# A graph layer on one core: eleven dense blocks instead of ten, scores summed on ScalarE, half-width marks

**Profile.** The page is one execution under the profiler, slowest core; times in us unless marked ns, Lnnn a source line. Parts: engine busy times, 40 slices in busy tenths (PEclk is TensorE's granted clock), DMA queues, the critical chain, the costliest instruction groups (busy, mean ns, idle before and its releaser), DMA issues.

```text
span 1460.9 us, 32082 instructions
## 1 busy us (share of the span) xinstructions
PE 1040.9 (71%) x9726; PEld 797.2 (55%) x9727; DVE 1040.6 (71%) x4361; ACT 461.2 (32%) x1302; POOL 785.0 (54%) x915
## 2 busy tenths in 40 slices
PE   2577666588899989426677677777877767777780
PEld 1466656467788878314555454555555545555550
DVE  7998888777878886316666666666675756666677
ACT  1235555501100122203333233333333333333346
POOL 6980000364466595766565656666656565655512
PEclk9859999889999999656876787867676778676775
DMA  2000000000000011335454454545454444544411
GB/s 79 1 0 0 0 0 0 1 1 2 3 2 3 7 46 50 94 118 147 144 147 132 140 147 136 145 144 153 135 144 141 134 142 141 143 141 137 139 41 46
DMA packets 76283, 121.35 MB, mean 83 GB/s; under 512 B 19642, under 2 KB 38894, under 8 KB 76142
## 3 DMA queue, kind: packets, MB, share of 16 engines
q0 software_dynamic: 23808, 65.04, 15.8%
q1 hardware_dynamic: 52334, 54.59, 12.7%
HBM read 112.79 MB, written 6.78 MB: 82 GB/s over the span
## 4 chain that ended last, share of the span: by engine, by line
DVE 41%; PE 25%; another core or an unknown queue 15%; issue 13%; POOL 2%; DVEq 2%; ACT 1%; POOLq 0%; ACTq 0%
PE bank L1743 8%; DVE t L1348 7%; DVE PQ L1415 6%; DVE stage L1007 5%; DVE region L1398 4%; PE bank L1633 4%; PE bank L1708 2%; DVE region L1431 2%; PE bank L1635 2%; DVE aggT L1007 2%; PE bank L1779 1%; PE bank L1840 1%; PE bank L1827 1%; DVE stage L1164 1%
## 5 line engine op out<-in xcount | busy, mean ns | idle before, releaser
L911 POOL DMA_INDIRECT region<-src_split,region x496 | 478.5, 965 | 311.6 <-remote 148.0
L1348 DVE SCALAR_TENSOR_TENSOR t<-bank,vec 128x128 f32<-128x128 f32 x496 | 114.1, 285 | 218.5 <-remote 200.1
L1743 PE MATMUL bank<-U,region 128*128 128x256 f16 (+1 forms) x1875 | 237.4, 280 | 4.9 <-DVE U L1147 3.8
L1818 PE MATMUL bank<-xs,region 128*128 128x128 f16 x520 | 126.1, 260 | 115.0 <-DVE PQ L1415 61.6
L1743 PEld LDWEIGHTS bank<-U,region 128*128 128x128 fp8e4 x1875 | 185.2, 100 | 37.4 <-DVE U L1147 4.4
L2065 ACT CAST region<-bank 128x512 f16<-128x512 f32 x260 | 140.1, 580 | 95.1 <-remote 58.5
L1963 ACT CAST region<-bank 128x500 f32 x202 | 119.9, 593 | 126.4 <-PE bank L1635 107.1
L2054 ACT ACTIVATE ws<-zs,b2s 128x4 f32<-128x4 f32 x124 | 36.9, 297 | 349.7 <-DVE t L1348 275.1
L1633 PE MATMUL bank<-stage 128*128 128x175 f16 x544 | 102.9, 272 | 59.4 <-DVE stage L1007 39.1
L1820 PE MATMUL bank<-region 128*128 128x128 f16 x520 | 130.7, 267 | 14.0 <-issue 13.7
L1840 PE MATMUL bank<-region 128*128 128x256 f16 x520 | 120.5, 360 | 24.8 <-issue 22.9
(11 more groups left out here) (271 smaller groups left out, 2333.4 us busy)
## 6 DMA issues: line engine op xcount, KB each, us to landing
region<-slot_rows SPq DMA_DIRECT2D x130, 256.0 KB
region<-src_split,region POOLq DMA_INDIRECT x496
region<-in_dst_dram SPq DMA_DIRECT2D x124, 64.0 KB
region<-tgt_split SPq DMA_DIRECT2D x124, 16.0 KB
src_split<-U SPq DMA_DIRECT2D x25, 64.0 KB, 1.5
src_split<-xs SPq DMA_DIRECT2D x25, 64.0 KB, 1.5
tgt_split<-q SPq DMA_DIRECT2D x25, 64.0 KB, 1.6
out_dram<-region SPq DMA_DIRECT2D x5, 256.0 KB, 2.3
```

The costliest lines, as they stand in the source:

```text
L911: nc.gpsimd.indirect_dma_start(out=G[:, p * TPS + i, :], out_offset=None, in_=src_split, in_offset=bass.IndirectOffsetOnAxis(ap=listed[n % ...
L1348: z = nc.vector.scalar_tensor_tensor(out=spare[i][:, :], in0=bank[q % 2][:, i * P:(i + 1) * P], scalar=0.0, in1=vec[:, W2, :], op0=ALU.max ...
L1743: z = nc.tensor.matmul(bank[2 * (k % 2) + p][:, 0:width], count[:, h, b * P:(b + 1) * P], U[k % 2][:, h, 0:width], start=h == 0, stop=h == ...
L1818: nc.tensor.matmul(to, here, p_table[:, h, 0:D], start=True, stop=False)
```

**Starting point.**

- median of 3 runs: 1461.11 us (1456.78 to 1462.63)
- profiled execution: 1462.64 us, span 1460.9 us
- busy in the span: PE 1040.9 us (71%), DVE 1040.6 (71%), POOL 785.0 (54%), ACT 461.2 (32%)
- 100 us from 1000 us on: PE 75.83, DVE 66.55, POOL 59.61, ACT 33.68; granted clock 0.72
- the chain of waits, whole span: DVE 41%, PE 25%, unknown releaser 15%, issue 13%
- GpSimd gathers: 496, first at 607.7 us

**Task.**

```python
# x: (3125, 128); src, dst: (103125,) sorted by dst, self loops included
x = layernorm(x + propagate(x, W))      # three hops over the edges, then a 128x128 product
def edge_attention(x):
    h = relu(concat([x[src], x[tgt]], 1) @ W1 + b1)        # per edge, 128 wide
    w = sigmoid(h @ W2 + b2)[:, 0]                         # one weight per edge
    agg = segment_sum(w[:, None] * x[src], tgt)
    return layernorm(x + agg) * gamma + beta
x = layernorm(x + edge_attention(x))
```

**Modification.** Eleven blocks are dense instead of ten, so the units rise from 130 to 143, the batches fall from 124 to 116, and the steps rise from 135 to 148. On DVE the four scoring instructions of a unit, each with an accumulator, become one over 512 columns that writes `max(x, 0) * W2` to a tile `terms`; ACT sums each 128 columns with four Identity activations that have an accumulator output, and then takes the sigmoids. `hot` is made for half as many columns (the marks were made twice over, and are now read twice by `weigh_pair`). The sort of the dense edges gets 22 halves instead of 20 and runs one half further ahead on GpSimd; the clearing of `aggT` moves behind GpSimd's last table row.

```diff
--- before.py
+++ after.py
@@ -48,9 +48,9 @@
     DEEP = 3
 
 
-    POOLED = 31
+    POOLED = 29
     BATCHES_POOLED = POOLED * BPS
-    FIRST_BLOCK = 15
+    FIRST_BLOCK = 14
     DENSE = NB - FIRST_BLOCK
     LISTS = 4
     HD = P // 2
@@ -146,11 +146,12 @@
         reused = taken[0]
         turned_hot = [carve(region, taken, [8 * P], f16) for _ in range(2)]
         slots_here = [carve(region, taken, [8 * P], f16) for _ in range(3)]
-        hot = [carve(region, taken, [2, P, 2], f16) for _ in range(2)]
+        hot = [carve(region, taken, [2, HD, 2], f16) for _ in range(2)]
+        hot_weights = [carve(region, taken, [4, HD, 2], f16) for _ in range(2)]
         hot_end = taken[0]
-        hot_weights = [carve(region, taken, [4, HD, 2], f16) for _ in range(2)]
         y_rows = [carve(region, taken, [2, 4 * D], f16) for _ in range(3)]
         att = carve(region, taken, [DENSE, D])
+        terms = [carve(region, taken, [4, D]) for _ in range(2)]
         q_pair = [carve(region, taken, [2, D], f16) for _ in range(2)]
         pair_z = [carve(region, taken, [4]) for _ in range(2)]
         pair_w = [carve(region, taken, [4]) for _ in range(2)]
@@ -229,7 +230,7 @@
 
 
         taken = [0]
-        marks = carve(stage, taken, [2, P, 2], f16)
+        marks = carve(stage, taken, [2, HD, 2], f16)
         key_marks = carve(stage, taken, [NB + 1, REACH], f16)
         restart = carve(stage, taken, [NB + 1, REACH], f16)
         key_hot = [carve(stage, taken, [NB + 1, REACH], f16) for _ in range(2)]
@@ -419,13 +420,13 @@
         turned_ready = sem("turned_ready")
         pair_psum = sem("pair_psum")
         pair_z_ready = sem("pair_z_ready")
+        pair_summed = sem("pair_summed")
         pair_w_ready = sem("pair_w_ready")
         hot_weighed = sem("hot_weighed")
         parts_copied = sem("parts_copied")
         parts_folded = sem("parts_folded")
         bucket_summed = sem("bucket_summed")
         att_taken = sem("att_taken")
-        counted = sem("counted")
         verdict_ready = sem("verdict_ready")
         verdict_psum = sem("verdict_psum")
         flag_ready = sem("flag_ready")
@@ -848,14 +849,14 @@
                     if hs < HALF_BLOCKS:
                         sort_keys(hs)
 
-            ahead = (2 * NB - 1) // 3 + 1
+            ahead = (2 * NB - 1) // 3 + 2
             sort_ahead(0, 1)
 
             link = chained(g, "keys", KEYS_DONE + 9, 1)
             nc.gpsimd.memset(fold[:, 0:HD], 0.0)
             nc.gpsimd.tensor_tensor(fold[:, HD:2 * HD], ident[:, 0:HD], ident[:, HD:P], ALU.add)
             nc.gpsimd.memset(fold[:, 2 * HD:3 * HD], 0.0)
-            nc.gpsimd.iota(marks[:, :, :, :], pattern=[[0, 4], [1, HD], [0, 2]], base=1, channel_multiplier=0,
+            nc.gpsimd.iota(marks[:, :, :, :], pattern=[[0, 2], [1, HD], [0, 2]], base=1, channel_multiplier=0,
                            allow_small_or_imprecise_dtypes=True)
             nc.gpsimd.memset(units[:, :], 1.0)
             nc.gpsimd.tensor_scalar(row_no[:, 0:1], place[:, :], 1.0, None, ALU.add)
@@ -890,14 +891,13 @@
                   .then_inc(pq_split, 1)
             for c in range(NB + 2):
                 split(c, c % 2)
-                n = due(c, 1, 3, HALF_BLOCKS - ahead + 1)
+                n = due(c, 2, 3, HALF_BLOCKS - ahead + 1)
                 if n is not None:
                     sort_ahead(ahead + n, ahead + n + 1)
-                if c == NB - 4:
-                    g.wait_ge(slots_psum, HALF_BLOCKS)
-                    g.wait_ge(slots_stored, 16 * DENSE)
-                    nc.gpsimd.memset(aggT[:, 0:NPAD], 0.0).then_inc(sums_zeroed, 1)
-
+
+            g.wait_ge(slots_psum, HALF_BLOCKS)
+            g.wait_ge(slots_stored, 16 * DENSE)
+            nc.gpsimd.memset(aggT[:, 0:NPAD], 0.0).then_inc(sums_zeroed, 1)
             for p in range(2):
                 g.wait_ge(p_tabled[p], 16 * ((NB + 1 - p) // 2))
                 g.wait_ge(y_tabled[p], 16 * ((NB + 1 - p) // 2))
@@ -1306,7 +1306,7 @@
                     sort_vector(2 * NB + c)
                 if normed:
                     if norm >= KEYS_FROM:
-                        dve.wait_ge(loads_ready, HALF_BLOCKS)
+                        dve.wait_ge(keyed, HALF_BLOCKS)
                     dve.wait_ge(dev_ready, norm + 1)
                     link(nc.vector.reciprocal(mv[:, 3:4], mv[:, 2:3]))
                     nc.vector.tensor_scalar(blk(ys, norm), v[:, :], mv[:, 0:1], mv[:, 3:4], ALU.subtract,
@@ -1404,18 +1404,17 @@
                 i, m = divmod(u, UNITS)
                 nc.vector.tensor_tensor(
                     hot[u % 2][:, :, :, :], marks[:, :, :, :],
-                    slots[:, i, m * 8 + 4:m * 8 + 8].rearrange("p (a t) -> p a t", t=2).unsqueeze(2).broadcast_to([P, 2, P, 2]),
+                    slots[:, i, m * 8 + 4:m * 8 + 8].rearrange("p (a t) -> p a t", t=2).unsqueeze(2).broadcast_to([P, 2, HD, 2]),
                     ALU.is_equal).then_inc(hot_ready, 1)
 
             def score_pair(u):
                 dve.wait_ge(pair_psum, u + 1)
                 if u >= 2:
                     dve.wait_ge(pair_w_ready, u - 1)
-                for i in range(4):
-                    z = nc.vector.scalar_tensor_tensor(
-                        out=unused[i][:, :], in0=bank[5][:, i * D:(i + 1) * D], scalar=0.0, in1=vec[:, W2, :],
-                        op0=ALU.max, op1=ALU.mult, accum_out=pair_z[u % 2][:, i:i + 1])
-                z.then_inc(pair_z_ready, 1)
+                nc.vector.scalar_tensor_tensor(
+                    out=terms[u % 2][:, :, :], in0=bank[5][:, :].rearrange("p (a k) -> p a k", k=D), scalar=0.0,
+                    in1=vec[:, W2:W2 + 1, :].broadcast_to([P, 4, D]), op0=ALU.max, op1=ALU.mult)\
+                    .then_inc(pair_z_ready, 1)
 
             def split_pair(u):
                 dve.wait_ge(pair_w_ready, u + 1)
@@ -1429,18 +1428,10 @@
                 dve.wait_ge(pair_weights_split, u + 1)
                 dve.wait_ge(hot_ready, u + 1)
                 nc.vector.tensor_tensor(
-                    hot_weights[u % 2][:, :, :, :],
-                    hot[u % 2][:, :, :, :].rearrange("p b (a r) t -> p (b a) r t", a=2),
-                    pair_split[u % 2][:, :, :, :].rearrange("p b a t -> p (b a) t").unsqueeze(2)
-                    .broadcast_to([P, 4, HD, 2]),
+                    hot_weights[u % 2][:, :, :, :].rearrange("p (b a) r t -> p b a r t", a=2),
+                    hot[u % 2][:, :, :, :].unsqueeze(2).broadcast_to([P, 2, 2, HD, 2]),
+                    pair_split[u % 2][:, :, :, :].unsqueeze(3).broadcast_to([P, 2, 2, HD, 2]),
                     ALU.mult).then_inc(hot_weighed, 1)
-
-            def count_landed():
-                nc.vector.scalar_tensor_tensor(
-                    out=landed_marks[:, :, :],
-                    in0=slots[:, :, :].rearrange("p i (m k) -> p (i m) k", k=8)[:, :, 0:4], scalar=0.5,
-                    in1=units[:, :].unsqueeze(1).broadcast_to([P, DENSE * UNITS, 4]), op0=ALU.is_gt, op1=ALU.mult,
-                    accum_out=landed[:, 0:1]).then_inc(counted, 1)
 
             def take_block(i):
                 dve.wait_ge(parts_folded, i + 1)
@@ -1470,8 +1461,6 @@
                 i = due(s, UNITS + 9, UNITS, DENSE - 1)
                 if i is not None:
                     take_block(i)
-                if s == 4:
-                    count_landed()
                 if s == 5:
                     judge_landed()
                 if s == 7:
@@ -1485,10 +1474,14 @@
                     targets(b // BPS + 1, (b // BPS + 1) % 2)
 
             def judge_landed():
-                link = chained(dve, "verdict", 0, 5)
+                link = chained(dve, "verdict", 0, 6)
                 AX = mybir.AxisListType
                 left = N - (NB - 1) * P
-                dve.wait_ge(counted, 1)
+                link(nc.vector.scalar_tensor_tensor(
+                    out=landed_marks[:, :, :],
+                    in0=slots[:, :, :].rearrange("p i (m k) -> p (i m) k", k=8)[:, :, 0:4], scalar=0.5,
+                    in1=units[:, :].unsqueeze(1).broadcast_to([P, DENSE * UNITS, 4]), op0=ALU.is_gt, op1=ALU.mult,
+                    accum_out=landed[:, 0:1]))
                 nc.vector.tensor_reduce(verdict[:, 1:2], indeg[:, :], AX.X, ALU.add)
                 nc.vector.tensor_reduce(excess[:, 2:3], indeg[:, :], AX.X, ALU.max)
                 nc.vector.tensor_reduce(excess[:, 1:2], indeg[:, 0:NB - 1], AX.X, ALU.min, negate=True)
@@ -1504,7 +1497,7 @@
                 nc.vector.tensor_copy(verdict_sums[:, 0:2], verdict[:, 0:2]).then_inc(verdict_ready, 1)
 
             def raise_flag():
-                link = chained(dve, "verdict", 5, 4)
+                link = chained(dve, "verdict", 6, 4)
                 dve.wait_ge(verdict_psum, 1)
                 nc.vector.tensor_copy(flag_f[:, 0:1], bank[6][0:1, 0:1])
                 nc.vector.tensor_scalar(flag_f[:, 1:2], bank[6][0:1, 1:2], float(E), None, ALU.not_equal)
@@ -2072,6 +2065,11 @@
 
```

(5 more changed lines are left out.)

**Forecast.** It took PE as the limit in slow moments and the loop between DVE and ACT in fast ones. Moved work plus 34, sort and clearing plus 3, scoring and marks minus 25: plus 12, to about 1473 us, range 1432 to 1512.

**After the run.** Slower: a run takes 1.0% more time than it did.

The changed kernel took 1476.6 us (median of 12, 1468.82 to 1485.3) against 1462.51 us for the kernel before (12 runs): ratio 1.0100, 95% interval 1.0068 to 1.0132, so about 1% slower.

The account below looks back on a forecast made before the run.

Parts of the forecast that it names:

- moved work: Units and batches: 13 units more and 8 batches fewer, 841 against 807 us, so plus 34.
- the sort: Sorting on GpSimd: two more half-blocks to sort and the later clearing add about 3 us.
- the scoring: Scoring and marks on DVE: about 0.2 us a step saved survives in PE-bound moments and returns some 25 us.
- the part said to survive where PE is the limit: Units and batches: of 0.35 to 0.4 us a step removed from DVE, about 0.2 survives in PE-bound moments.
- fast moments: When the DVE-ACT loop is the limit: ACT's sums lengthen it to 4.2 to 4.6 us against 3.73, eating the saving.
- The strongest other way: Score bank freed early removes most of PE's 58.5 us wait, clock stays higher, ACT's sums hide: 1425 us; faster 0.35.

**Why the prediction came out right in time and wrong in its sum.**

The prediction said 1473 us, somewhat slower, from a sum of plus 34 for moved work, plus 3 for the sort, minus 25 for the scoring. The kernel took 1476.6 us, against 1462.5 before. Direction and time were right; the terms were not.

**The main cause of the loss is a shift of GpSimd's sorting steps by one node in the third hop**, not anything in the stretch of units and batches. The hops took 332.0 us instead of 309.7 (the third alone 133.3 instead of 108.3), with PE stopped for 10.9 us behind ACT's copy of turned slots and for 8.0 us behind DVE's `ys`. With the steps put back at nodes 1, 4, 7 and all else as changed, the hops took 313.1 us (the third 113.1) and those waits 3.2 and 1.3 us, and the kernel stood at 1.0024 of the one before (1.0005 to 1.0042), against 1.0100 and 1.0143 in two measurements of the changed kernel. The same shift in the kernel before, with two halves less to sort, made it 0.54% slower (0.33 to 0.75). The prediction's step "two more half-blocks to sort and the later clearing add about 3" is the one that failed: it priced the added work, which comes to 3.4 us by the hops together (4.8 by the third alone), and did not ask what else waits behind GpSimd when that work moves. The later clearing cost nothing to speak of: from the end of the hops to the first gather 14.2 us instead of 13.7.

**The moved work, taken together with the half-width marks, cost nothing, where plus 34 us was forecast.** The term took a step with a batch at 6.15 us and one without at 4.0. From the starts of successive units' scoring in the traces, a step with a batch took 6.02 us on average before and 5.65 after, one without 4.20 and 4.23:

| kernel | steps with a batch | us each | without | us each | sum |
|---|---|---|---|---|---|
| before | 119 | 6.02 | 10 | 4.20 | 758 |
| after | 111 | 5.65 | 31 | 4.23 | 758 |
| after, sort earlier | 111 | 5.60 | 31 | 4.11 | 749 |
| after, sort earlier, scores on DVE | 111 | 5.68 | 31 | 3.73 | 746 |

The error was to carry the cost of a step with a batch over to another mixture of steps. That it fell by 0.3 to 0.4 us, with scores on either engine, is measured; whether by marks of half the width (294 ns instead of 425) or because more steps without a batch let the others catch up was not separated. The moved work alone may therefore still cost something that the marks gave back. Together they rather gained: on one chip, with the new scoring and the sort's old place in both, the time from the first gather to the last unit's product was 809.2 us with ten dense blocks and full marks, and 800.8 us with eleven and half marks, in one execution each. So the changed kernel's 811.3 us in its first profiled execution were long; a second one took 797.9 us.

**The scoring saved nothing, where 25 us was forecast for it and the marks.** The instruction costs were nearly right: DVE's four scorings, about 0.9 us, became one of 0.684 us. Four sums on ACT were put at 1.4 to 2.0 us and took 1.28. What was wrong was the part said to survive where PE is the limit. In the kernel before, the new scoring alone gave 1.0012 (0.9993 to 1.0030); in the changed one with the sort put back, 1.0024 with scores on ACT and 1.0022 on DVE. By the table, sums on ACT make a step without a batch 0.38 us longer (4.11 against 3.73) and one with a batch 0.08 us shorter: 31 x 0.38 - 111 x 0.08 = plus 3 us, from one execution each, so nothing that can be told from zero. The prediction also let ACT's sums go onto the path from one unit's scores to the next and eat the saving in fast moments; that was right, and by the times nothing of it was left. With the sort in its old place, the sums on ACT took 34.5 us of work from DVE (476.5 to 442.0 us, in the window of 640 to 1380 us), and DVE's idle time before it takes up a unit's sigmoids, which stand behind the sums on ACT, rose from 0.7 to 31.9 us. Of these the trace names ACT for 15.2 us, and for most of the rest it names no releaser; this is one execution of each, on two chips.

The Trainium skill, page "ScalarE: Activation LUTs", section "What ACT_TABLE_LOAD costs", gives an ACTIVATE with immediate scale and bias 186 ns + 0.833 ns per element, and about 93 ns more for each operand that is a pointer. For 128 elements that is an estimate of 293 ns; the sums here took 300 ns, and the normalisation with two pointers, from which the prediction was made, 481 ns. This trace agrees.

**The strongest other way**, 1425 us by an early release of the score bank, did not come, although its first half did where the scoring alone was changed: PE's wait behind the scores fell from 58.5 to 39.2 us in the kernel before, and from 98.0 to 70.7 us in the changed kernel with the sort in its old place. With the sort late it did not fall (72.6 and 73.6 us), and two kernels with the same scoring differ as much: 58.5 us before, 73.6 with the sort shifted. The time followed in none of the three pairs. The other half, that ACT's sums hide, failed in the changed kernel by the waits of DVE just told; in the kernel before DVE's work fell by 35.3 us in 740 without a gain in time, and where it waited instead was not followed.

So the sort was put about 20 us too low, the moved work some 34 us too high (with the marks) and the gain of the scoring 25 us too high, in directions that mostly cancel. The right total was luck and is no proof of its terms; only the split by stages showed which held.

**What to carry to other kernels.**

When a change moves background work on a helper engine, price the places where other engines wait behind it and not only its duration: here bursts of 8 to 9 us of sorting, one node later, met an in-order chain over GpSimd, ACT and PE and cost 19 us in a stage that the change was not about. Compare stage by stage before explaining a difference; first and last starts of three lines were enough here. A wait that shrinks is no time gained until it is seen where the engines wait instead. And a cost per step holds for the mixture of steps in which it was measured.

**What the runs showed of the hardware.**

ACT shows an accumulator read as a row of its own: 189 ns, yet four sums with their reads start 0.29 to 0.31 us apart, so that most of it is hidden behind the next sum. TensorE's granted clock was 0.98 of full speed (nearly always its upper level, 2.4 GHz) in the third hop with the sort in its old place, and 0.91 in the changed kernel, where PE had stopped three times for 4.5 to 5.8 us:

```profile
480.40:593.50 113.10, 108.18 (x933) 93.92 (x934) 90.37 (x229) 25.37 (x103) 82.61 (x174) 0.98 0.14 38
```

```profile
483.00:616.30 133.30, 114.01 (x933) 96.74 (x934) 90.59 (x229) 25.95 (x103) 85.42 (x174) 0.91 0.11 33
```

The columns are window, length, busy time and instructions of PE, weight loads, DVE, ACT and POOL, then the granted clock, DMA share and GB/s. The same 933 matmuls kept PE busy for 5.8 us longer, so of the 20.2 us about 14 are idle time, and the other 6 go with the lower clock. In the windows 516 to 523, 550 to 557 and 567 to 574 us the granted clock was 0.51, 0.52 and 0.52, almost throughout the lower level, 1.2 GHz; PE was idle from 512.1 to 516.6, from 547.3 to 553.1 and from 563.8 to 568.9 us.
